# Weight residuals by TensorE and ScalarE instead of GpSimd, and another order in the prologue

### Which function is being tuned?

```python
def time_mix_layer(x, ln_w, ln_b, Wk, Wv, Wr, Wo):     # twice
    normed = layer_norm(x, ln_w, ln_b)
    k, v = normed @ Wk.T, normed @ Wv.T
    r = sigmoid(normed @ Wr.T)
    states = scan(state = 0.95 * state + 0.05 * (k * v))   # along the tokens
    return x + (r * states) @ Wo.T

x = layernorm(h + time_mix_layers(h))
logits = x @ router_w + router_b                  # 8 experts, top 2, softmax of the two
pos = cumulative count of each expert's picks     # at most 307 tokens of a sequence per expert
expert_inputs = buf.at[expert, pos].add(x)
o = silu((einp @ w_c_fc + b_fc) * (einp @ w_gate + b_gate)) @ w_c_proj + b_proj
out = layernorm(x + sum over the two picks of prob * o[expert, pos])
```

### What does the change do?

The residual of a weight is no longer a GpSimd subtraction: TensorE adds up `ident @ w_in` (f32) and `minus @ high` (f32r) in a PSUM bank (`split`, with `minus` the negative identity), and ScalarE copies the bank out (`low`). The weight buffer lies in two ring slots of `x_ln` instead of `prod`. All 16 splits go through one bank, so each waits for the copy of the one before; `out` and the router of batch 0 leave that bank and share `ps_o`. SyncE requests `b_proj` and the projection weights ahead of experts 4 to 7, and these ahead of batch 2's input. In the lists, batch 1 now starts its first layer's products after batch 0's routing, `mix` is cut into `kv` and `scan`, and the first statistics of batch 2 come after the slots; rstd of batch 1 stands at two other places among the scatters. Filling matmuls (`FILL`) are fewer.

```diff
-TENSOR_HEAD = [("turn", 0, 0), ("kvr", 0, 0), ("turn", 0, 1), ("kvr", 0, 1), ("out", 0, 0), ("out", 0, 1),
-               ("turn", 0, 2), ("kvr", 0, 2), ("turn", 0, 3), ("kvr", 0, 3), ("turn", 1, 0), ("out", 0, 2),
-               ("out", 0, 3), ("kvr", 1, 0), ("turn", 0, 4), ("turn", 1, 1), ("turn", 0, 5), ("logits", 0, 0),
-               ("logits", 0, 1), ("out", 1, 0), ("count", 0, 0), ("kvr", 1, 1), ("out", 1, 1), ("turn", 1, 2),
-               ("kvr", 1, 2), ("turn", 1, 3), ("kvr", 1, 3), ("out", 1, 2), ("out", 1, 3)]
-SCALAR_HEAD = [("turned", 0, 0), ("high", 0, 0), ("kr", 0, 0), ("turned", 0, 1), ("high", 1, 0), ("kr", 0, 1),
-               ("turned", 0, 2), ("high", 2, 0), ("kr", 0, 2), ("turned", 0, 3), ("high", 3, 0), ("kr", 0, 3),
-               ("turned", 1, 0), ("high", 4, 0), ("high", 5, 0), ("kr", 1, 0), ("turned", 0, 4), ("turned", 1, 1),
-               ("high", 6, 0), ("turned", 0, 5), ("high", 7, 0), ("lead", 0, 0), ("kr", 1, 1), ("turned", 1, 2),
-               ("kr", 1, 2), ("turned", 1, 3), ("kr", 1, 3)]
-VECTOR_HEAD = [("stats", 0, 0), ("stats", 0, 1), ("norm", 0, 0), ("norm", 0, 1), ("mix", 0, 0), ("mix", 0, 1),
-               ("add", 0, 0), ("stats", 0, 2), ("add", 0, 1), ("stats", 0, 3), ("norm", 0, 2), ("norm", 0, 3),
-               ("skip_sum", 0, 0), ("stats", 1, 0), ("mix", 0, 2), ("norm", 1, 0), ("mix", 0, 3), ("add", 0, 2),
-               ("stats", 0, 4), ("add", 0, 3), ("stats", 1, 1), ("norm", 0, 4), ("stats", 0, 5), ("norm", 1, 1),
-               ("norm", 0, 5), ("mix", 1, 0), ("top", 0, 0), ("top", 0, 1), ("choice", 0, 0), ("add", 1, 0),
-               ("rows", 0, 0), ("stats", 1, 2), ("mix", 1, 1), ("norm", 1, 2), ("add", 1, 1), ("stats", 1, 3),
-               ("norm", 1, 3), ("skip_sum", 1, 0), ("mix", 1, 2), ("mix", 1, 3), ("add", 1, 2), ("stats", 1, 4),
-               ("add", 1, 3), ("stats", 2, 0), ("stats", 1, 5), ("stats", 2, 1)]
-POOL_HEAD = [("rstd", 0, 0), ("rstd", 0, 1), ("low", 0, 0), ("low", 1, 0), ("rstd", 0, 2), ("rstd", 0, 3),
-             ("low", 2, 0), ("rstd", 1, 0), ("low", 3, 0), ("low", 4, 0), ("rstd", 0, 4), ("rstd", 1, 1),
-             ("rstd", 0, 5), ("low", 5, 0), ("low", 6, 0), ("low", 7, 0), ("shares", 0, 0), ("scatter", 0, 0),
-             ("scatter", 0, 1), ("rstd", 1, 2), ("scatter", 0, 2), ("scatter", 0, 3), ("rstd", 1, 3),
+TENSOR_HEAD = [("turn", 0, 0), ("kvr", 0, 0), ("turn", 0, 1), ("kvr", 0, 1), ("out", 0, 0), ("split", 0, 0),
+               ("out", 0, 1), ("split", 0, 1), ("split", 1, 0), ("turn", 0, 2), ("kvr", 0, 2), ("turn", 0, 3),
+               ("split", 1, 1), ("kvr", 0, 3), ("out", 0, 2), ("split", 2, 0), ("out", 0, 3), ("split", 2, 1),
+               ("split", 3, 0), ("turn", 0, 4), ("split", 3, 1), ("turn", 0, 5), ("logits", 0, 0), ("logits", 0, 1),
+               ("turn", 1, 0), ("split", 4, 0), ("split", 4, 1), ("count", 0, 0), ("kvr", 1, 0), ("turn", 1, 1),
+               ("kvr", 1, 1), ("out", 1, 0), ("split", 5, 0), ("out", 1, 1), ("split", 5, 1), ("split", 6, 0),
+               ("turn", 1, 2), ("kvr", 1, 2), ("turn", 1, 3), ("kvr", 1, 3), ("split", 6, 1), ("out", 1, 2),
+               ("split", 7, 0), ("out", 1, 3), ("split", 7, 1)]
+SCALAR_HEAD = [("turned", 0, 0), ("high", 0, 0), ("kr", 0, 0), ("turned", 0, 1), ("kr", 0, 1), ("low", 0, 0),
+               ("high", 1, 0), ("low", 0, 1), ("low", 1, 0), ("turned", 0, 2), ("kr", 0, 2), ("turned", 0, 3),
+               ("low", 1, 1), ("kr", 0, 3), ("high", 2, 0), ("low", 2, 0), ("high", 3, 0), ("low", 2, 1),
+               ("low", 3, 0), ("turned", 0, 4), ("low", 3, 1), ("turned", 0, 5), ("high", 4, 0), ("turned", 1, 0),
+               ("low", 4, 0), ("low", 4, 1), ("lead", 0, 0), ("kr", 1, 0), ("turned", 1, 1), ("kr", 1, 1),
+               ("high", 5, 0), ("low", 5, 0), ("low", 5, 1), ("high", 6, 0), ("low", 6, 0),
+               ("turned", 1, 2), ("kr", 1, 2), ("turned", 1, 3), ("kr", 1, 3), ("low", 6, 1), ("high", 7, 0),
+               ("low", 7, 0), ("low", 7, 1)]
+VECTOR_HEAD = [("stats", 0, 0), ("stats", 0, 1), ("norm", 0, 0), ("norm", 0, 1), ("kv", 0, 0), ("scan", 0, 0),
+               ("kv", 0, 1), ("add", 0, 0), ("scan", 0, 1), ("stats", 0, 2), ("add", 0, 1), ("stats", 0, 3),
+               ("norm", 0, 2), ("norm", 0, 3), ("skip_sum", 0, 0), ("stats", 1, 0), ("kv", 0, 2), ("scan", 0, 2),
+               ("kv", 0, 3), ("add", 0, 2), ("scan", 0, 3), ("stats", 0, 4), ("add", 0, 3), ("stats", 0, 5),
+               ("norm", 0, 4), ("norm", 0, 5), ("norm", 1, 0), ("stats", 1, 1), ("top", 0, 0), ("top", 0, 1),
+               ("choice", 0, 0), ("rows", 0, 0), ("norm", 1, 1), ("kv", 1, 0), ("scan", 1, 0), ("kv", 1, 1),
+               ("add", 1, 0), ("scan", 1, 1), ("stats", 1, 2), ("add", 1, 1), ("stats", 1, 3), ("norm", 1, 2),
+               ("norm", 1, 3), ("skip_sum", 1, 0), ("kv", 1, 2), ("scan", 1, 2), ("kv", 1, 3), ("add", 1, 2),
+               ("scan", 1, 3), ("stats", 1, 4), ("add", 1, 3), ("stats", 1, 5)]
+POOL_HEAD = [("rstd", 0, 0), ("rstd", 0, 1), ("rstd", 0, 2), ("rstd", 0, 3), ("rstd", 1, 0), ("rstd", 0, 4),
+             ("rstd", 0, 5), ("rstd", 1, 1), ("shares", 0, 0), ("scatter", 0, 0),
+             ("scatter", 0, 1), ("scatter", 0, 2), ("rstd", 1, 2), ("scatter", 0, 3), ("rstd", 1, 3),
              ("scatter", 0, 4), ("scatter", 0, 5), ("scatter", 0, 6), ("scatter", 0, 7), ("rstd", 1, 4),
-             ("rstd", 1, 5), ("rstd", 2, 0), ("rstd", 2, 1)]
-
-
-
-FILL = {("weights", 0, 0): 12, ("turn", 0, 0): 5, ("kvr", 0, 0): 5, ("kvr", 0, 1): 1, ("turn", 0, 2): 11,
-        ("kvr", 0, 2): 4, ("kvr", 0, 3): 1, ("turn", 0, 4): 3, ("turn", 0, 5): 6, ("turn", 1, 2): 9, ("kvr", 1, 2): 2,
-        ("kvr", 1, 3): 2, ("slots", 0, 0): 10}
+             ("rstd", 1, 5)]
...
+POOL_FIRST = [("rstd", 2, 0), ("rstd", 2, 1)]
...
+
+
+
+FILL = {("weights", 0, 0): 12, ("turn", 0, 0): 5, ("kvr", 0, 0): 5, ("kvr", 0, 1): 1, ("turn", 0, 2): 3,
+        ("kvr", 0, 2): 4, ("kvr", 0, 3): 1, ("turn", 0, 4): 2, ("turn", 0, 5): 2, ("slots", 0, 0): 10}
 
 
...
+        minus = sb("minus", [P, P], F32R)
...
-        w_in = prod[:, :, :, :].rearrange("p r c s -> p r (c s)")[:, :, 0:2 * H]
+        w_in = x_ln[:, 2:4, :, :].rearrange("p r j d -> p r (j d)")
...
-            return pair[1][1] if b == 0 and n % 2 else ps_o
+            return ps_o
 
         def route_banks(b):
 
-            return (pair[1][1],) * 3 if b == 0 else bank
+            return (ps_o,) * 3 if b == 0 else bank
...
-                    sp.wait_ge(weights_split, e - 1)
+                    sp.wait_ge(weights_apart, 2 * (e - 1))
                 sp.dma_start(w_in[:, e % 2, 0:H], w_gate[e]).then_inc(expert_weights_in[e % 2], 16)
                 sp.dma_start(w_in[:, e % 2, H:2 * H], w_fc[e]).then_inc(expert_weights_in[e % 2], 16)
...
-            for e in range(4, E):
-                load_expert(e)
             sp.dma_start(bproj_sb[:, :, :], b_proj.rearrange("e a d -> (e a d)").partition_broadcast(P))\
               .then_inc(bproj_in, 16)
             for e in range(E):
                 sp.dma_start(proj_sb[:, e, :, :], w_proj[e].rearrange("(c p) d -> p c d", p=P)).then_inc(proj_in, 16)
+            for e in range(4, E):
+                load_expert(e)
             load_x(2)
             load_slots(0, range(GROUPS))
...
-                if b == 0 and c > 2:
-                    pe.wait_ge(x_added, c - 2)
-                elif b == 1:
+                if b < 2 and c > 1:
                     pe.wait_ge(x_added, c - 1)
-                elif b > 1 and n % 2 == 0:
+                if b == 1 and n == 0:
+                    pe.wait_ge(rows_made, 1)
-                elif b > 1 and n % 2 == 0:
+                if b > 1 and n % 2 == 0:
...
+            def split(e, which):
+
+                hi = (gate_hi, fc_hi)[which]
+                if e == 0 and which == 0:
+                    pe.wait_ge(minus_made, 1)
+                if which == 0:
+                    pe.wait_ge(weights_high, e + 1)
+                if e or which:
+                    pe.wait_ge(weights_split, 2 * e + which)
+                nc.tensor.matmul(pair[1][1][:, :], ident[:, :], w_in[:, e % 2, H * which:H * which + H],
+                                 start=True, stop=False)
+                nc.tensor.matmul(pair[1][1][:, :], minus[:, :], hi[:, e, :], start=False, stop=True)\
+                  .then_inc(weights_apart, 1)
+
+            stages = {"turn": turn, "kvr": kvr, "out": out, "logits": logits, "count": count, "split": split}
...
-                        pe.wait_ge(weights_split, e + 1)
+                        pe.wait_ge(weights_split, 2 * (e + 1))
                 if c == 0 and not later(b):
                     for read in (r_copied, k_copied, kv_made):
                         pe.wait_ge(read, nth(1, 4, 4))
                     pe.wait_ge(rows_made, 1)
+                    pe.wait_ge(weights_split, 2 * E)
...
+            def low(e, which):
+
+                act.wait_ge(weights_apart, 2 * e + which + 1)
```

(39 more changed lines are left out.)

### Where does the old version spend its time?

How to read it: one execution, slowest core, us unless ns; L and a number is a source line. 1 busy time by engine, 2 the same in 40 slices (tenths; PEclk the granted TensorE clock), 3 DMA queues, 4 the chain that set the end, 5 groups by cost and what they waited for, 6 DMA issues and landing times.

```text
span 391.6 us, 6793 instructions
## 1 busy us (share of the span) xinstructions
PE 318.7 (81%) x2171; PEld 270.1 (69%) x2171; DVE 268.8 (69%) x846; ACT 158.8 (41%) x292; POOL 208.7 (53%) x245
## 2 busy tenths in 40 slices
PE   6966657666999999999999999999999898794000
PEld 3433343334996988999788899989999897794000
DVE  6598978377784787778878779795446775751244
ACT  1624421121554464545545553545554544451000
POOL 4437763887015464315546665737766667301674
PEclk9999975988899999999999999999999999999555
DMA  7762266113102211511111152223263132121112
GB/s 240 216 58 79 83 199 183 44 36 106 44 19 71 63 48 47 147 34 46 31 35 56 44 162 74 57 65 99 66 184 81 50 97 72 50 59 33 43 51 67
DMA packets 53058, 31.73 MB, mean 81 GB/s; under 512 B 12704, under 2 KB 48807, under 8 KB 53024
## 3 DMA queue, kind: packets, MB, share of 16 engines
q1 hardware_dynamic: 47840, 22.99, 21.3%
q0 software_dynamic: 4096, 8.06, 7.3%
q10 hardware_dynamic: 1088, 0.26, 0.3%
HBM read 18.92 MB, written 12.71 MB: 81 GB/s over the span
## 4 chain that ended last, share of the span: by engine, by line
PE 54%; DVE 14%; POOL 12%; issue 11%; DMA 5%; ACT 4%; POOLq 0%; DVEq 0%; ACTq 0%; SPq 0%
PE ps_o L622 17%; POOL picked L1114 4%; POOL slot_rows L1084 3%; DMA picked<-expert_rows,row_from 2%; PE pair0g L608 2%; PE bank L587 2%; PE bank L489 2%; PE bank L499 2%; PE bank L497 2%; PE pair1g L608 2%; PE pair0g L610 2%; PE pair0g L609 2%; PE bank L469 2%; DVE prod L998 2%; PE pair1g L610 2%
## 5 line engine op out<-in xcount | busy, mean ns | idle before, releaser
L622 PE MATMUL ps_o<-proj_sb,hidden 128*104 128x128 f32 x768 | 96.8, 274 | 2.8 <-DVE o_sb L1007 2.1
L1114 POOL DMA_INDIRECT picked<-expert_rows,row_from x64 | 66.2, 1035 | 53.3 <-DVE prod L998 18.5
L1084 POOL DMA_INDIRECT slot_rows<-x_ln,row_to x64 | 71.6, 1119 | 42.9 <-DVE prod L998 24.4
L622 PEld LDWEIGHTS ps_o<-proj_sb,hidden 128*104 128x104 f32 x768 | 89.9, 170 | 5.0 <-issue 2.5
L735 ACT ACTIVATE gate_s<-pair0g,bgate_sb 128x308 f32<-128x308 f32 x64 | 33.1, 516 | 80.7 <-PE pair0g L610 79.9
L998 DVE SCALAR_TENSOR_TENSOR prod<-pair1h,bfc_sb,gate_s 128x308 f32<-128x308 f32 x64 | 34.0, 531 | 23.9 <-ACT gate_s L735 23.4
L742 ACT ACTIVATE hidden<-prod 128x616 f32<-128x616 f32 x64 | 45.5, 711 | 8.7 <-DVE prod L998 8.7
L998 DVE SCALAR_TENSOR_TENSOR prod<-pair0h,bfc_sb,gate_s 128x308 f32<-128x308 f32 x64 | 34.0, 532 | 20.6 <-ACT gate_s L735 19.6
L735 ACT ACTIVATE gate_s<-pair1g,bgate_sb 128x308 f32<-128x308 f32 x64 | 32.9, 514 | 20.8 <-PE pair1g L610 20.2
L608 PE MATMUL pair1g<-slotT_hi,gate_hi 128*128 128x308 f32 x64 | 26.2, 410 | 4.5 <-DVE prod L998 4.5
L1063 POOL TENSOR_TENSOR rstd<-shifted,power 128x4 f32<-128x4 f32 x24 | 25.5, 1063 | 2.0
(11 more groups left out here) (148 smaller groups left out, 718.7 us busy)
## 6 DMA issues: line engine op xcount, KB each, us to landing
slot_x<-slot_rows SPq DMA_DIRECT2D x20, 256.0 KB, 3.6
expert_rows<-o_sb SPq DMA_DIRECT2D x32, 156.0 KB
x_in<-in_L_attn_h SPq DMA_DIRECT2D x4, 512.0 KB, 5.6
prod<-in_L_ffn_w_gate SPq DMA_DIRECT2D x8, 256.0 KB, 2.7
prod<-in_L_ffn_w_c_fc SPq DMA_DIRECT2D x8, 256.0 KB, 3.1
proj_sb<-in_L_ffn_w_c_proj SPq DMA_DIRECT2D x8, 256.0 KB, 5.8
out<-picked SPq DMA_DIRECT2D x16, 128.0 KB, 2.1
slot_rows<-slot_x SPq DMA_DIRECT2D x5, 256.0 KB, 4.5
```

The costliest lines, as they stand in the source:

```text
L622: mm = nc.tensor.matmul(ps_o[0:PART, P * part:P * part + P], hidden[:, e % 2, c, PART * part:PART * part + PART], proj_sb[:, e, c, :], sta ...
L1084: nc.gpsimd.indirect_dma_start(out=slot_rows, out_offset=bass.IndirectOffsetOnAxis(ap=row_to[:, c:c + 1], axis=0), in_=x_ln[:, b % RING, c ...
L1114: nc.gpsimd.indirect_dma_start(out=picked[:, j, k, :], out_offset=None, in_=expert_rows[b % 2], in_offset=bass.IndirectOffsetOnAxis(ap=row ...
```

### How fast was the old version?

| | us |
|---|---|
| median of 3 runs (390.69 to 393.67) | 393.39 |
| profiled execution, its own time | 393.32 |
| span of its trace | 391.6 |
| TensorE busy in the span | 318.7 (81%) |
| VectorE busy | 268.8 (69%) |
| GpSimd busy | 208.7 (53%) |
| ScalarE busy | 158.8 (41%) |

### What was predicted before the run?

A chain through batch 0 alone bounds the kernel to about 98 us, then TensorE; 8 us won, less perhaps 2 for splits and about 1 for GpSimd's wait, left about 5 off 393.39: 388.4 us, between 384.5 and 392.5.

### Faster or slower?

| | before | after |
|---|---|---|
| median, us (10 runs each) | 393.53 | 398.38 |
| lowest to highest, us | 390.64 to 394.76 | 397.32 to 400.29 |
| profiled execution, its own time, us | 393.32 | 398.56 |
| span of its trace, us | 391.6 | 396.8 |
| GpSimd busy, us | 208.7 | 187.7 |

A forecast was written before the change was run, and what follows sets the result against it.

The forecast's parts named there:

- the gain of the first part: Up to batch 0's normalised output: faster normalisations and batch 1's moved behind batch 0's second layer give 8 us.
- the splits ahead of the router: From the second layer to the logits: five splits on TensorE delay that part by perhaps 2 us.
- the late expert: Projection requests ahead of expert 4 on SyncE: expert 4 at 50 us, row numbers at about 58.5 to 59.5, not 64.57.
- the scatters: From row numbers to slot reload: 27.6 us as before, plus about 1 us GpSimd wait for batch 1's moments.
- The way to the other side: Late experts 4 to 7 hold TensorE and ScalarE; batch 1 ends the prologue some 4 us later: 397 us; slower 0.09.
- the rest: After about 98 us TensorE is busy nearly all the time, so a shorter prologue should move everything behind it rigidly.

### Why was the prediction wrong?

The forecast was 388.4 us (384.5 to 392.5), faster; measured were 398.38 us against 393.53, slower by a ratio of 1.0107 to 1.0167.

**The main cause is the order of SyncE's requests: expert 4's weights came behind the projections, and the routing of batch 0 waited for them.** With the requests of experts 4 to 7 alone put back ahead of the projections, the changed kernel took 391.21 instead of 398.38 us, below the 393.45 of the kernel before. The mechanism, in the changed kernel's trace: the projections held the queue from 39.89 to 47.62 us, and expert 4's high part began at 53.54 us. TensorE had come to that expert's split (the two products that make a weight's residual) at 54.74 - 5.06 = 49.68 us and waited 5.06 us for it. Behind the split in its order stood the count of batch 0's picks, from which the row numbers for the scatters are made. The picks stood at 52.28 us; the count began at 60.23. With the requests put back it began at 52.85 us.

**Right: the gain of the first part.** The forecast counted 8 us up to batch 0's normalised output, from two normalisations that GpSimd's subtractions had slowed and from moving batch 1's behind batch 0's. Batch 0's took 1.12 us instead of 4.95. Batch 1's took 1.11 us instead of 3.02 and came behind it. The output stood at 44.99 us instead of 52.97: 8.0 us. The Trainium skill, SBUF — State Buffer, section "SBUF: two separate sides", says that VectorE in some modes and GpSimd take turns at a shared pair of ports, each for a whole instruction. The trace agrees in size: 4.95 - 1.11 = 3.8 us is three GpSimd subtractions of 1.27 us.

**Too large, and helped by luck: the splits ahead of the router.** The forecast charged them with 2 us. From batch 0's normalised output to its picks the changed kernel took 7.3 us, 0.9 less than before (8.2). But the router's products ran at a granted clock of 1.00 there, and at 0.50 in the kernel before. The router and the picks of before, then the router of after:

```profile
54.51 3.56 PE L531 MATMUL pair1h<-router_sb,picked 128*128 128x8 f32 x16 [0.78 <-ACT picked L686]
60.87 0.29 DVE L916 TENSOR_TENSOR chosen<-expert_id,top_f 128x128 bf16<-128x128 f32 x1
```

```profile
47.26 1.92 PE L540 MATMUL ps_o<-router_sb,picked 128*128 128x8 f32 x16 [0.78 <-ACT picked L710]
```

Without these 1.6 us the stretch would have been about 0.7 us longer than before, an estimate from the same rows. The forecast had no term for the clock.

**Right in kind, far too small in size: the late expert. This is the step that failed most.** The forecast did say that the projections, now ahead, delay expert 4, and put it at 50 us and the row numbers at 58.5 to 59.5. Its other terms, 8 us won less 2 us for the splits, already give 64.57 - 8 + 2 = 58.6 us, so the late expert was charged with 0 to 1 us. It cost about 7: 7.2 us by the run with the requests put back, and in the traces the picks were 8.9 us early (52.28 against 61.16 us) and the row numbers, at 63.56 us, 1.0. Two sizes were off. Expert 4 was requested at 47.66 us (41.69 with the requests put back), and its last transfer landed 4.98 us after its own request, at 53.51 us and not at 50; an expert's fc weights took a median of 3.1 us before. And the two splits after the wait ran at a granted clock of 0.50: their f32 products took 2.07 and 2.08 us, and 1.02 and 1.13 us at 1.00 in the trace with the requests put back.

**Wrong: nothing was charged for batch 2's statistics.** The forecast left out that they moved behind the low parts of batch 0's slots, on VectorE's path to the first product of the experts. There they held the first product until 2.3 us after the last low part, while TensorE waited 2.49 us for it. With these statistics alone put back, the changed kernel took 396.60 instead of 398.38 us; moved alone into the kernel before they cost 1.5 us (394.95 against 393.45).

**About right: the scatters.** The forecast gave 27.6 us from the row numbers to the reload and about 1 us more, for GpSimd's wait for batch 1's moments. It took 29.0 us (63.56 to 92.55); 1.31 us of it is that wait.

**The way to the other side** was put at 397 us: late experts hold TensorE and ScalarE in order, the router comes as late as before, and batch 1 instead of the scatters ends the prologue. The first part happened, at the count instead of the router: TensorE waited 5.06 us and ScalarE 6.42. The last did not: the chain that ended last still runs through the last scatter and the reload, and batch 1 held the scatters by the same 1.31 us when the routing was 7.8 us earlier. So the time came near in part by luck.

**Wrong: the rest did not move rigidly.** The forecast let everything behind the first expert products move with the prologue. In the pair of profiled executions the changed kernel is 2.1 us behind at the first product, 2.7 at the fifth and 5.2 at the end.

**The sum,** in these two executions and the forecast's terms: the row numbers came 4.6 us later than the middle of their range (63.56 against 59.0), the scatters took 0.4 us more than forecast, the first product came 1.7 us later after the reload's request than before (9.2 us instead of 7.5), and 3.1 us were lost from there to the end. These are 9.8 of the 10.2 us between 388.4 and 398.56; rounding the gain up from 4.6 to 5 is the rest. With the requests and the statistics both put back the kernel took 389.10 us against 393.45 before, 4.35 less. That this is near the forecast gain of 5 is in part luck: the forecast meant its 5 us for the kernel with the late requests and the moved statistics.

**What stays open.** Of the 2.5 us lost behind the fifth product, 1.6 us are a stretch at half clock at 253 to 256 us, and 1.2 us a reload of batch 3's slots: SyncE waited 4.0 us for the scattered rows there, against 2.3 before; 0.2 us came back at the end. This second step, of about 1 us, is in the traces of all the kernels that hold the change, and not where only the statistics were moved in the kernel before. What causes it was not tried.

### What carries over to other kernels?

SyncE sent its requests in the order of the program, so each stood on the path of all behind it: expert 4 went out at 47.66 us behind the projections, and at 41.69 us ahead of them. Before a bulk load is put ahead, ask which of the loads behind it gates an engine that works in order, and whether work that needs no load stands behind that wait (here the count stood behind a split). Where a buffer is freed earlier, as here, ask also what the freed engine hands the time to: 8.9 us were won up to batch 0's picks, and 7.9 of them went into the next wait and the slow splits behind it. And in the last few us ahead of a long stretch that one engine bounds, 2.4 us of work on another engine that nobody there needs was paid for the most part: 1.5 us where it was moved alone into the kernel before, 1.8 where it was put back alone.

### What was not expected of the hardware?

The granted clock of TensorE around the routing differed between executions with the same work ahead: 1.00 from 47 to 57 us in the trace with the request put back, 0.61 from 47 to 60 us in the trace with both put back, after 17.49 and 17.56 us busy of the 20 us before. At the lower of its two levels (1.2 instead of 2.4 GHz) each product took about twice its time, and the row numbers came 3.5 us later. Why these two differ is open. In the kernel before, the granted clock was 0.55 from 52 to 67 us. In the changed kernel the granted clock was 0.66 from 47 to 62 us, where TensorE waited 5.06 us for expert 4, so that wait came together with products of twice the length; that it caused them is not shown, as in the trace with both put back TensorE waited at most 0.8 us at a time there and the clock fell all the same.
